# A fused 2D convolution split into a projection and diagonal taps, and the term x*D moved from VectorE to TensorE, in a selective-scan network

### What is the reference?

```python
x = x + _L0_conv_ref(_gn(x), ...)        # _gn: group norm, no affine part

def _L0_conv_ref(x, in_proj_w, conv2d_w, m_..., out_proj_w):
    xp = x.transpose(0, 2, 3, 1)
    xz = jnp.einsum('bhwc,ec->bhwe', xp, in_proj_w)
    x_in, x_gate = jnp.split(xz, 2, axis=-1)
    xc = depthwise_3x3_same(x_in, conv2d_w)            # one 3x3 filter per channel
    x_act = jax.nn.silu(xc).reshape(B, H * W, di)
    ym = _mamba(x_act, ...)
    ym = ym.reshape(B, H, W, di) * jax.nn.silu(x_gate)
    return jnp.einsum('bhwd,cd->bhwc', ym, out_proj_w).transpose(0, 3, 1, 2)

def _mamba(u, ...):
    xm, z = split(u @ in_w.T)
    xm = silu(causal_conv1d(xm, 3 taps) + c1_b)
    dt_r, Bm, Cm = split(xm @ xp_w.T)
    dt = softplus(dt_r @ dt_w.T + dt_b);  A = -exp(A_log)
    # for every position t, channel d, state n
    h = exp(dt_t * A) * h + (dt_t * x_t) * B_t
    y_t = sum_n h * C_t
    y = (y + xm * Dp) * silu(z)
    return y @ out_w.T
```

### What does the change do?

The 2D convolution is no longer fused. The projection weights are scaled by the group norm (a 97th row carries its shift, and a 97th row of the input is a mask that is 1 inside the image, loaded by a transfer of its own); the projection is made once on the tile with its halo, ScalarE copies it to SBUF (`xi`), and the nine taps are diagonal 64x64 products on it. The normalisation pass of ScalarE over the input and GpSimd's making of the fused taps are gone. `x*D` is added in `ps_y` by two diagonal 64x64 products per tile, and ScalarE copies the sum to `xs`, where VectorE made the update. `cdiag` is loaded instead of computed. The diff, cut to its core:

```diff
-        taps = early_x[:, 0:9 * DI].rearrange("p (t c) -> p t c", t=9)
+        taps = early_x[:, 0:27 * 64].rearrange("p (n t c) -> p n t c", n=3, t=9)
         xin = early_x[:, 9 * DI:].rearrange("p (k b n) -> p k b n", k=2, b=2)
         xa, dx = (early_delta[:, n * 3 * TC:(n + 1) * 3 * TC].rearrange("p (t n) -> p t n", t=3) for n in range(2))
-        wgate = sb("wgate", [128, DI])
+        ddiag = sb("ddiag", [128, 2, 64])
+        xi = early_delta[:, 9 * TC - 2 * HALO:].rearrange("p (i n) -> p i n", i=2)
+        w_in = sb("w_in", [128, 2, 2, DI])
...
+            for rows in (slice(0, C), slice(C, C + 1)):
+                sp.dma_start(xin[rows, k, :, :], xin_v[t, k][rows]).then_inc(xin_in[k], 16)
...
+                load_xin(sp, 0, 0)
+                for n in (2, 0, 1):
+                    sp.dma_start(taps[:, n, :, :].rearrange("p t c -> p (t c)"), w["taps"][:, 576 * n:576 * n + 576])\
+                      .then_inc(taps_in, 16)
...
-                for t in range(9):
-                    nc.gpsimd.tensor_tensor(taps[0:C, t, :], taps[0:C, t, :], win[:, :], ALU.mult)
...
+                nc.vector.tensor_copy(shift[:, :, C], nb).then_inc(V.sem, 1)
+                dve.wait_ge(s_w, 4 * 16)
+                for b in range(B):
+                    nc.vector.tensor_scalar(w_in[0:C, b, :, :].rearrange("c h m -> c (h m)"), w_raw, rs[:, b:b + 1], None,
+                                            ALU.mult)
...
+                    nc.tensor.matmul(ps_x[0:C + 1, 0, b, 0:2 * DI], shift[:, b, :], w_raw, start=True, stop=True)\
+                      .then_inc(shifted, 1)
...
+                    nc.scalar.activation(w_in[C:C + 1, b, :, :].rearrange("c h m -> c (h m)"),
+                                         ps_x[C:C + 1, 0, b, 0:2 * DI], ACT.Copy)
...
-                CONV_FROM = 13
-                CONV_AT = [0, 2, 5, 8, 11, 14, 16, 18, 20, 22, 24, 27]
-
-                LEAD_IN_FROM = 8
-                LEAD_IN_AT = [0, 3, 6, 9, 12, 15, 18, 21, 24, 27]
-
-                def conv_product(r, par, n):
-                    banks = filter_banks(r + 2, par)
-                    tile, tap = (2, 0, 1)[n // 9], n % 9
-                    dy, dx_ = tap // 3, tap % 3
-
-                    def window(b):
-                        return xin[:, par, b, :].rearrange("c (h w) -> c h w", w=W + 2)[:, dy:dy + ROWS, dx_:dx_ + W]
-                    if tile < 2:
-                        ins = mm(banks[tile], taps[:, tap, 0:128], window(tile), tap == 0, tap == 8)
-                    else:
-                        for b in range(2):
-                            ins = mm(banks[2][64 * b:64 * b + 64], taps[:, tap, 128:DI], window(b), tap == 0, tap == 8)
-                    if tap == 8:
-                        ins.then_inc(PC.sem, 1)
+                CONV_FROM = 14
+                CONV_AT = [0, 1, 2, 7, 11, 12, 14, 17, 19, 21]
+
+                LEAD_IN_FROM = 1
+                LEAD_IN_AT = [0, 1, 2, 2, 3, 5, 7, 8, 10, 11, 12, 14, 16, 19, 21]
+
+                def in_proj(c, par, n):
+
+                    out = in_proj_banks(c, n)
+                    if c == 1 and n != 2 or c > 1:
+                        before = {2: (c - 1, "xi1"), 0: (c, "xi2"), 1: (c, "xi0")}[n]
+                        wait_step(pe, XI, *before)
+                    if n == 1 and c > 1:
+                        wait_step(pe, AX, c, "raw2")
+                    for hf in range(2):
+                        at = slice(hf * HALO // 2, (hf + 1) * HALO // 2)
+                        for to, b, ch in {0: ((0, 0, 0),), 1: ((0, 1, 64), (64, 1, 0)), 2: ((0, 0, 128), (64, 1, 128))}[n]:
+                            size = 128 if n == 0 else 64
+                            ins = mm(out[to:to + size, hf, 0:HALO // 2], w_in[0:C + 1, b, 0, ch:ch + size],
+                                     xin[0:C + 1, par, b, at], True, True)
+                    ins.then_inc(PI.sem, 1)
+
+                def window(n, dy, dx_, lines):
+                    return xi[:, n, :].rearrange("c (h w) -> c h w", w=W + 2)[:, dy + lines.start:dy + lines.stop, dx_:dx_ + W]
+
+                def conv_part(r, par, n):
+
+                    c = r + 2
+                    banks = filter_banks(c, par)
+                    if n in (0, 1, 11):
+                        in_proj(c, par, {0: 2, 1: 0, 11: 1}[n])
+                        return
+                    if n < 11:
+                        tap = n - 2
+                        if tap == 0:
+                            wait_step(pe, XI, c, "xi0" if c > 1 else "xi2")
+                            pe.wait_ge(taps_in, 48)
+                        src = window(0, tap // 3, tap % 3, slice(0, ROWS))
+                        for swap in range(2):
+                            for half in range(2):
+                                rows, to = 64 * half, 64 * (half ^ swap)
+                                ins = mm(banks[2 + swap][to:to + 64, swap * TC // 2:(swap + 1) * TC // 2],
+                                         taps[rows:rows + 64, 2, tap, :],
+                                         src[rows:rows + 64, swap * ROWS // 2:(swap + 1) * ROWS // 2, :],
+                                         tap == 0, tap == 8)
+                        if tap == 8:
+                            ins.then_inc(PC.sem, 1)
+                        return
+                    tap = n - 12
+                    if tap == 0:
+                        wait_step(pe, XI, c, "xi1")
+                        if c == 0:
+                            wait_step(pe, AX, c, "raw2")
+                    for tile in range(2):
+                        src = window(1 - tile, tap // 3, tap % 3, slice(0, ROWS))
+                        for half in range(2):
+                            rows, to = 64 * half, 64 * (half ^ tile)
+                            ins = mm(banks[tile][to:to + 64], taps[rows:rows + 64, tile, tap, :], src[rows:rows + 64],
...
-                                         p[:, (sv + g // 2) % NPR, g % 2, :], quad == 0, quad == 3)
+                                         p[:, (sv + g // 2) % NPR, g % 2, :], quad == 0, False)
+                            if quad == 3:
+                                for half in range(2):
+                                    at = slice(64 * half, 64 * half + 64)
+                                    ins = mm(ps_y[at, (3 * pv + tile) % 2, :], ddiag[at, tile // 2, :], xs[at, pv, tile, :],
+                                             False, True)
...
+                LEAD_IN_SPLIT_AT = {12: ("hi0", "hi1", "mid0"), 15: ("hi2",), 17: ("mid1",), 19: ("mid2",)}
                 RAW_AT = 18
+                COPY_AT = {14: ("xi2",), 15: ("xi0",), 18: ("xi1",)}
+                LEAD_IN_COPY_AT = {1: ("xi2",), 2: ("xi0",), 10: ("xi1",), 12: ("raw2",)}
...
+                    nc.scalar.activation(xa[:, 2, first], banks[2][:, first], ACT.Copy)
+                    nc.scalar.activation(xa[lower, 2, second], banks[3][upper, second], ACT.Copy)
+                    nc.scalar.activation(xa[upper, 2, second], banks[3][lower, second], ACT.Copy).then_inc(AX.sem, 1)
...
+                        for tile, at, mine in ((0, 11, S), (1, 19, S), (2, 3, post)):
+                            if s == at and mine:
+                                rr, pv = (r, par) if tile < 2 else (r - 1, 1 - par)
+                                wait(act, y_summed, rr * (UN // 2) + 4 * (tile + 1))
+                                nc.scalar.activation(xs[:, pv, tile, :], ps_y[:, (3 * pv + tile) % 2, :], ACT.Copy)\
+                                    .then_inc(y_out, 1)
...
-                        if conv and s == (0 if r == -1 else 6):
-
-                            act.wait_ge(xin_in[k], t * 16 + 16)
-                            act.wait_ge(coef_picked, r + 3)
-                            xrows = xin[0:C, par, :, :].rearrange("c b (h w) -> c b h w", w=W + 2)
-                            for b in range(2):
-                                for part, (y0, y1) in enumerate(((0, 1), (1, ROWS + 1), (ROWS + 1, ROWS + 2))):
-                                    at = xrows[:, b, y0:y1, 1:W + 1]
-                                    ins = nc.scalar.activation(at, at, ACT.Identity, bias=coefcol[:, b, part, 1:2],
-                                                               scale=coefcol[:, b, part, 0:1])
-                            ins.then_inc(x_normed, 1)
...
+                                tile = int(name[2])
+                                wait_step(act, PI, r + 2, f"ip{tile}")
+                                wait_step(act, PC, *((r + 2, "cv2") if tile == 1 else (r + 1, "cv1")))
+                                if post and tile != 1:
+                                    wait(act, stored, (q + 1) * 16 + 16)
+                                nc.scalar.activation(xi[:, int(tile == 0), :].rearrange("p (h n) -> p h n", h=2),
+                                                     in_proj_banks(r + 2, tile)[:, :, 0:HALO // 2], ACT.Copy).then_inc(XI.sem, 1)
...
```

(101 more changed lines are left out.)

50 lines of the change are left out of this document (24 added, 26 removed).

### Where does the old version spend its time?

The page is one execution under the profiler, slowest core; times in us unless marked ns, Lnnn a source line. Parts: engine busy times, 40 slices in busy tenths (PEclk is TensorE's granted clock), DMA queues, the critical chain, the costliest instruction groups (busy, mean ns, idle before and its releaser), DMA issues. The chain is left out here.

```text
span 1211.9 us, 12930 instructions; the slowest of 8 cores (1201.3 to 1211.9 us)
## 1 busy us (share of the span) xinstructions
PE 958.6 (79%) x3722; PEld 353.1 (29%) x3722; DVE 921.5 (76%) x1272; ACT 706.2 (58%) x1395; POOL 683.8 (56%) x394
## 2 busy tenths in 40 slices
PE   0789798998898898998898875654379499959993
PEld 0223122222222222222222210100067355545541
DVE  4101999989989989989989999998256367625785
ACT  0255775785785785785785684352145335426783
POOL 5002687887887887887787888876411033300222
PEclk9999899999999999999999995775689889879995
DMA  8016889779889789888777678882266892184011
GB/s 215 0 39 158 195 209 203 180 202 211 175 204 202 180 200 210 179 203 197 172 214 201 174 200 201 208 201 55 65 204 157 185 201 106 54 180 79 1 53 52
DMA packets 81990, 191.66 MB, mean 158 GB/s; under 512 B 10496, under 2 KB 42368, under 8 KB 80608
## 3 DMA queue, kind: packets, MB, share of 16 engines
q1 hardware_dynamic: 79120, 176.07, 62.4%
q10 hardware_dynamic: 2800, 14.77, 3.5%
HBM read 155.15 MB, written 35.65 MB: 157 GB/s over the span
## 5 line engine op out<-in xcount | busy, mean ns | idle before, releaser
L818 POOL TENSOR_TENSOR p<-h,c_t 128x1024 f32<-128x1024 f32 x192 | 452.3, 2357 | 149.0 <-DVE h L800 138.9
L800 DVE TENSOR_TENSOR_SCAN h<-da,hst,ps_x 128x512 f32<-128x512 f32 x384 | 468.9, 1263 | 0.0
L643 ACT ACTIVATE da<-dtb,a_neg 128x512 f32<-128x512 f32 x384 | 254.5, 712 | 139.7 <-DVE h L800 95.2
L792 DVE TENSOR_TENSOR ps_x<-ps_x,b_t 128x512 f32<-128x512 f32 x384 | 245.4, 685 | 109.5 <-PE ps_x L423 109.5
L423 PE MATMUL ps_x<-dx_stack,xsel 128*128 128x512 bf16 x384 | 125.6, 411 | 97.3 <-DVE h L800 96.2
L423 PE MATMUL ps_y<-p,ysel 128*32 128x512 f32 x768 | 117.3, 688 | 4.9 <-POOL p L818 4.9
L423 PE MATMUL ps_pp<-early_x 128*128 128x512 f32 x252 | 119.4, 605 | 0.0
L423 PEld LDWEIGHTS ps_x<-dx_stack,xsel 128*128 128x128 bf16 x384 | 25.8, 99 | 247.8 <-DVE h L800 183.3
L1329 POOL TENSOR_TENSOR early_x<-early_x,mix_coef 128x384 f32<-128x384 f32 x33 | 33.0, 999 | 114.1 <-DVE early_x L1305 114.1
L1427 POOL TENSOR_TENSOR b_out<-b_t,b_o 96x512 f32<-96x512 f32 x16 | 20.9, 1308 | 114.1 <-DVE b_o L1568 106.1
L423 PE MATMUL ps_y<-early_x 128*64 128x512 f32 x252 | 61.3, 617 | 12.4 <-ACT early_x L758 12.4
(11 more groups left out here) (188 smaller groups left out, 1557.6 us busy)
## 6 DMA issues: line engine op xcount, KB each, us to landing
dtb<-dt_rows SPq DMA_DIRECT2D x192, 512.0 KB, 7.6
dx_rows<-dx_parts SPq DMA_DIRECT2D x24, 384.0 KB, 3.9
dx_stack<-dx_rows SPq DMA_DIRECT2D x72, 128.0 KB, 4.2
dt_rows<-dt SPq DMA_DIRECT2D x96, 64.0 KB, 6.6
b_at<-spectrum SPq DMA_DIRECT2D x6, 768.0 KB, 18.9
b_dd<-spectrum_back SPq DMA_DIRECT2D x12, 384.0 KB, 11.8
dft_fwd<-in_dft ACTq DMA_DIRECT2D x1, 4224.0 KB, 20.3
b_t<-bc_rows SPq DMA_DIRECT2D x8, 512.0 KB, 8.4
```

Of the source, the lines that this page charges most:

```text
L643: ins = nc.scalar.activation(da[:, sv % NDA, j, :], dtb[:, sv % NDT, j, :], ACT.Exp, scale=a_neg[:, 2 * sv + j:2 * sv + j + 1])
L792: nc.vector.tensor_tensor(bu[:, j, :], bu[:, j, :], b_t[:, par, b, :], ALU.mult)\
L800: ins = nc.vector.tensor_tensor_scan(h[:, s % NH, j, :], decay[:, j, :], bu[:, j, :], hst[:, 2 * s + j:2 * s + j + 1], ALU.mult, ALU.add)
L818: return nc.gpsimd.tensor_tensor(out, a, b, op)
```

### How fast was the old version?

| | before |
|---|---|
| median of 3 runs | 1206.31 us (1204.72 to 1237.19) |
| profiled execution, its own time | 1213.74 us |
| its span, slowest core | 1211.9 us |
| PE, DVE, ACT, POOL busy | 958.6, 921.5, 706.2, 683.8 us |
| first scan step on VectorE | 118.10 us |
| 480 to 570 us: PE, DVE, ACT, POOL busy | 81.93, 86.54, 65.07, 73.64 of 90 us |
| 750 to 840 us (the last run, no convolution) | 52.16, 90.00, 37.38, 65.66 of 90 us |
| granted TensorE clock in these two stretches | 0.98, 0.67 |

### What was predicted before the run?

VectorE was taken to set the scan's pace, with TensorE nearly as full; 17 (updates) + 4 (their waiting) + 12 (broadcast waits) + 19 (lead-in) - 7 (copies) = 45 us off 1206, so 1161 us, range 1142 to 1182.

### What happened to the run time?

Run time went down by 3.1%.

The changed kernel takes 1167.64 us (median of 4 runs) where the kernel before takes 1205.51 us: the ratio is 0.9687, with a 95% interval of 0.9665 to 0.9709. It is 38 us faster. One of the four executions of each kernel was in a slower state of the chip (1208.45 and 1237.19 us); the ratio leaves these two out.

A forecast was written before the change was run, and what follows sets the result against it.

The forecast's parts named there:

- The lead-in, predicted 19 us: Stretch before VectorE's first scan step at 118.1 us: about 9 us off the first run's convolution, 10 off the second's.
- 9 us for the first run's convolution: Lead-in: this convolution, wholly on the path from 37.3 to 62.5 us, falls to about 16 us plus copies, giving 9.
- 10 for the second's: Lead-in: the second run's convolution starts earlier and ScalarE's normalisation pass is gone, taken as 10 us.
- What goes from VectorE: 17.4 us of updates.: Scan on VectorE: the 24 updates of xs fall away, 17.4 us, as VectorE sets the pace.
- I credit half of the 25 us of waits, 12 us.: Scan: VectorE waits about 25 us for TensorE's broadcasts into ps_x; half, 12 us, was to go.
- I charge 7 us: Cost: in-order TensorE waits for ScalarE's three xi and three y copies per run ahead of broadcasts, 7 us in all.
- And their 4.5 us of waiting.: VectorE: 4.5 us of waiting belonging to the 24 updates of xs was to go with them.
- Net about 8 us less per run: TensorE per run: fused 25.9 us replaced by taps about 12, projection 3.5 and diagonal products 2.7, net 8 less.
- The way in which it would have ended slower: TensorE: quadrant taps overlap only in pairs, taps take 23 us a run, about 1235 us total; slower by over 2%: 0.03.

### Why was the prediction right, and where its terms missed?

The prediction was 1161 us (1142 to 1182), faster; the measured time is 1168 us against 1206. The direction, the range and the two places of the gain, lead-in and scan, were right. The split between them and the reason given for the scan's part were not.

**The main cause.** It is the split convolution, which gives three quarters of the gain by itself. The work taken from VectorE gives little without it. The split convolution starts earlier in the lead-in, and a run's convolution takes 19.6 us of TensorE instead of 25.9; TensorE's queue works in order, and the fused products in it held back the broadcasts that VectorE waits for. (A run is one of the eight passes of the scan, 512 positions each, in 24 steps.) With the split convolution alone (x*D left on VectorE) the kernel took 1177.0 us, 28.4 of the 37.9 us: the first scan step came 21.9 us earlier and the scan stretch was 4.3 us shorter. With the move of x*D alone it took 1202.7 us, 2.7 us less than before. On top of the split convolution the move is worth 9.3 us. The scan stretch, in us:

| | x*D on VectorE | x*D on TensorE and ScalarE |
|---|---|---|
| fused convolution | 720.6 | 718.2 |
| split convolution | 716.3 | 706.5 |

**The lead-in, predicted 19 us, measured 22.3.** The prediction took 9 us for the first run's convolution, as the shorter work of its products and copies, and 10 for the second's. In the medians of the cores, the first product behind the first convolution starts at 48.1 instead of 62.7 us. Of this gain of 14.5 us only 4.1 are the convolution with its copies. The other 10.4 are its earlier start, at 26.9 instead of 37.4 us, which the sum left out. The group norm ended 2.6 us earlier, and the remaining 7.8 us are what the kernel before did behind it: its trace shows a wait for all the constants, 4.75 us in which VectorE built `cdiag`, and 2.84 us in which ScalarE normalised the input. No run changed these alone. So the 9 us were too many for what they stood for, and it is luck that the lead-in's sum came out near.

From that product to the first scan step it was 7.8 us less (47.5 instead of 55.3), where 10 were predicted, from an earlier placement and the missing normalisation pass. With the placement put back to the late one, the first scan step stayed (96.1 us against 95.5). With the taps of that run doubled on top, it moved to 105.3 us; TensorE then worked 28.1 us on this convolution, where the late placement alone has 16.5 and the fused form 24.2. So the volume on TensorE is what counted, and the place in the queue did not. As the doubled form costs more than the fused one, a small part for the missing normalisation pass is not excluded. With eight of nine taps left out in the second run and all later ones, the step came only 1.5 us earlier: below the cost of the split form it is set by something else, in the trace of the changed kernel the transfer of `dx_stack`, for which TensorE idles 6.64 us.

**"What goes from VectorE: 17.4 us of updates."** These are the 24 updates of `xs`, y + x*D. This is the step that failed as it was reasoned. The prediction had read VectorE as the pace of the scan and the update as time that falls away. With the fused convolution most of it did not: with x*D moved alone the scan stretch was 2.4 us shorter, as VectorE's waits for the broadcasts in `ps_x` rose from 22.7 to 33.8 us. The start-to-start time of the runs (medians of the cores, in us) shows that in the runs with a convolution next to nothing was gained:

| run | 1 | 2 | 3 | 4 | 5 | 6 | 7 | 8 |
|---|---|---|---|---|---|---|---|---|
| before | 89.1 | 90.9 | 90.9 | 91.9 | 90.9 | 90.9 | 89.0 | 85.8 |
| x*D moved, fused | 88.7 | 90.5 | 91.1 | 91.1 | 90.7 | 91.1 | 88.2 | 84.5 |
| split, x*D on VectorE | 87.7 | 89.8 | 90.5 | 90.7 | 90.3 | 90.6 | 89.8 | 85.8 |
| changed kernel | 87.7 | 89.7 | 89.4 | 88.7 | 88.8 | 88.7 | 88.5 | 83.8 |

Runs 7 and 8 make no convolution. There the move alone gained 0.8 and 1.3 us, also less than a run's three updates of 0.72 us. A fused run of the middle took about 91 us whoever adds x*D. With both parts the runs with a convolution fell by 1.2 to 3.2 us, runs 5 and 6 by 2.1 and 2.2, about the three updates.

**"I credit half of the 25 us of waits, 12 us."** These are VectorE's waits in the scan for the broadcasts in `ps_x`, which a less full TensorE was to shorten. With the split convolution alone the waits for `ps_x` fell by 4.4 us, from 22.7 to 18.3, and with the whole change by 6.0, to 16.7. What went are the waits at steps 14, 16 and 18 of a run (0.82, 0.34 and 0.37 us in one run of the kernel before, from 297 to 389 us), where the fused products stood before the broadcast. The rest of them is not the convolution's: with eight of nine taps left out the scan stretch was 706.4 us, the same as with all (706.5). What remains in most runs are two waits, of 1.53 to 1.63 and of 0.67 us, at steps 10 and 11, behind the projection of `gs`, ScalarE's copy of it and the step sizes; they stood in the kernel before as 1.25 and 0.67.

**"I charge 7 us", for TensorE standing behind ScalarE's copies.** The size was near, the way was another. VectorE itself now waits for ScalarE's `hst`, 4.9 us, and for GpSimd, 1.2 us, and 1.6 us are lost behind the scan. With either half of the change alone, all waits of VectorE in the scan other than those for `ps_x` were about 1 us.

**"And their 4.5 us of waiting."** The wait before the last update was to go away with the updates. It was behind the last scan, for the last sum over the states. It did not go away: ScalarE now waits for the same sum, and for the two diagonal products behind it (1.97 us). The stretch from the last scan to the next stage took 28.2 us instead of 26.6; with x*D moved alone, and the same products in it, it took 26.6, so the reason for the 1.6 us stays open.

**"Net about 8 us less per run" on TensorE.** This was the price of the new convolution and of the diagonal products, worked out from the twelve 64x64 products of the conv1d. They gave the right price for a tap at full speed: one full tap takes 0.88 us (7.96 us for nine, in the lead-in). The Trainium skill says, under "TensorEngine Tiling (Array Packing)", Tiling Modes, that the array can work as four independent 64x64 tiles that run in parallel; this trace agrees, as 36 products of 512 columns take 7.96 us and not four times that. But a run's convolution takes 19.6 us, not 15.5, and the diagonal products 3.2 instead of 2.7: 3 us less per run than before, not 8. The nine full taps take 9.5 us, cut in pieces by other products (8.6 with x*D left on VectorE). The nine half-width ones take 6.0 us in most runs and 4.3 in some. From 480 to 570 us, about one run, TensorE stands waiting for ScalarE's copies (1.2 us, then 1.3 us at "issue"), and the half-width taps behind them run slow. The windows of the changed kernel (busy time and count of TensorE, its weight loads, VectorE, ScalarE, GpSimd, then the granted clock, and last the share and GB/s of the transfers) show it:

```profile
508.00:512.00 4.00, 1.92 (x10) 0.87 (x6) 4.00 (x5) 4.00 (x9) 2.60 (x2) 1.00 1.05 304
512.00:515.80 3.80, 3.36 (x32) 2.36 (x36) 3.80 (x5) 3.72 (x8) 3.73 (x3) 0.56 1.03 253
515.80:520.00 4.20, 4.20 (x55) 1.68 (x48) 4.20 (x6) 0.10 (x2) 4.13 (x4) 0.99 0.99 274
```

TensorE is busy for 1.92 of 4 us, then works at a granted clock of 0.56, close to the lower level of 1.2 GHz. In the timeline the pairs of records of the half-width taps start 0.42 us apart there, and 0.22 us apart at 0.99:

```profile
513.31 0.68 PE L431 MATMUL ps_y<-early_delta,early_x 64*64 64x256 f32 x2
513.73 0.68 PE L431 MATMUL ps_y<-early_delta,early_x 64*64 64x256 f32 x2
...
518.66 0.38 PE L431 MATMUL ps_y<-early_delta,early_x 64*64 64x256 f32 x2
518.88 0.38 PE L431 MATMUL ps_y<-early_delta,early_x 64*64 64x256 f32 x2
```

The same page of the Trainium skill warns, under Performance Considerations, that tiling makes TensorE faster but not the evacuation of PSUM. In this trace it shows only as the two waits of TensorE for the copies of `xi`, 0.72 us each.

**The way in which it would have ended slower** was that the quadrant taps overlap only in pairs. They overlap fourfold: in pairs, the 36 products would have taken about twice the 7.96 us (estimated from the 0.88 us that four of them take).

The sum, 45 us where 38 were measured, came this close because errors cancelled in part: the lead-in gave 3 us more than the 19 predicted, the scan and the stretch behind it 12.5 us where 26 were predicted, and about 3 us of the measured gain lie in no stretch that the traces separate.

### What carries over to other kernels?

When two engines are both near 90% busy, as TensorE (82 of 90 us) and VectorE (87 of 90) were here, the work taken from one is a gain only as far as the other does not hold it back. Look at the sum of the engine's waits for the other and the work to be removed, and ask whether the wait would simply grow into the gap (here, in one run with x*D moved alone, 3.45 us of waits and 2.2 us of updates became 5.6 us of waits). Price the two halves of a change by each one alone: here one alone gave 28.4 us, the other 2.7, and both 37.9. For the volume on TensorE this kernel had a knee: from the fused to the split form it moved the time, and from the split form to a ninth of its taps the scan stretch stayed (706.5 and 706.4 us). A step that starts earlier can be worth more than one that is shorter: in the lead-in it was 10.4 us against 4.1.

### What did the runs show of the hardware that was not expected?

Work taken out of TensorE came back in part as a lower clock. With eight of nine taps left out in the runs from the second on the granted clock of 480 to 570 us was 0.85 instead of 0.96, and TensorE's busy time fell by 6.5 us only (79.59 to 73.10). With the first run's convolution cut to one tap, the products behind it took 2.05 and 1.91 us instead of 1.10 and 1.02, and 3.0 of the 9.6 us gained were lost by the first conv1d product. The granted clock that the profile lists for that stretch is 1.00, so that this is the clock is inferred from the doubled durations alone and not shown. The changed kernel's first taps look the same: their pairs of records start 0.43 us apart up to 34.6 us and 0.21 us apart behind it, at a listed clock of 1.00 throughout. In the steady run, after a stretch with 1.92 of 4 us busy, the clock was 0.56 for 3.8 us. "TensorE: Matmul & The Clock Gate" of the Trainium skill, Part 1, says that the throttled clock is the default and that activity releases it; the 0.56 behind the idle stretch and the 0.99 behind the busy one agree with that.
